# Moving the cut at zero from VectorE to GpSimd, and a quarter of the counting from TensorE to ScalarE, in a graph-convolution kernel

**Profiler page.** The page is one execution under the profiler, slowest core; times in us unless marked ns, Lnnn a source line. Parts: engine busy times, 40 slices in busy tenths (PEclk is TensorE's granted clock), DMA queues, the critical chain, the costliest instruction groups (busy, mean ns, idle before and its releaser), DMA issues.

```text
span 1018.5 us, 9362 instructions
## 1 busy us (share of the span) xinstructions
PE 1003.3 (99%) x3439; PEld 465.4 (46%) x3439; DVE 930.3 (91%) x467; ACT 926.8 (91%) x451; POOL 807.7 (79%) x1076
## 2 busy tenths in 40 slices
PE   8999999999999999999999999999999999999996
PEld 5543444444444444444444444444444444444785
DVE  0899999999999989999998999999899998989994
ACT  6789999989898998989999898998989899899994
POOL 6497989888998978888887897888798798879401
PEclk9999999999999999999999999999999999999998
DMA  9988998889799888979888897988889898898701
GB/s 314 348 291 270 312 310 276 303 279 315 255 319 306 284 280 288 316 243 315 292 285 281 281 313 252 318 290 277 296 268 310 277 296 282 284 315 264 255 6 33
DMA packets 167728, 282.59 MB, mean 277 GB/s; under 512 B 83072, under 2 KB 100096, under 8 KB 167680
## 3 DMA queue, kind: packets, MB, share of 16 engines
q0 software_dynamic: 147456, 269.03, 79.2%
q1 hardware_dynamic: 19648, 12.73, 4.1%
q10 hardware_dynamic: 576, 0.20, 0.1%
HBM read 277.17 MB, written 4.19 MB: 276 GB/s over the span
## 4 chain that ended last, share of the span: by engine, by line
PE 89%; ACT 4%; DVE 3%; issue 3%; DMA 1%; SPq 0%; POOL 0%; POOLq 0%; DVEq 0%
PE acc L594 77%; PE work L579 6%; ACT t_tiles L448 2%; ACT junk L436 1%; DVE a_tiles L340 1%; PE work L566 1%; PE acc L544 1%; ACT a_tiles L427 1%; DVE t_tiles L349 1%; DMA g_sb<-in_x 1%; PE acc L618 1%; PE work L618 1%; PE acc L633 1%; PE work L557 1%; PE acc L604 0%
## 5 line engine op out<-in xcount | busy, mean ns | idle before, releaser
L724 POOL DMA_DIRECT2D a_tiles<-in_adj x1024 | 748.3, 739 | 156.6 <-PE work L579 91.8
L594 PE MATMUL acc<-t_tiles,g_sb 128*128 128x512 f32 x1920 | 842.1, 596 | 2.8 <-ACT t_tiles L448 2.8
L349 DVE STREAM_TRANSPOSE t_tiles<-a_tiles 128x4096 f32<-128x4096 f32 x128 | 568.1, 4438 | 31.1 <-ACT a_tiles L427 30.2
L594 PEld LDWEIGHTS acc<-t_tiles,g_sb 128*128 128x128 f32 x1920 | 360.3, 190 | 460.9 <-issue 455.6
L448 ACT ACTIVATE t_tiles<-t_tiles 128x4096 f32<-128x4096 f32 x128 | 461.8, 3608 | 60.5 <-DVE t_tiles L349 60.5
L427 ACT ACTIVATE a_tiles<-a_tiles 128x4096 f32<-128x4096 f32 x105 | 378.6, 3605 | 0.0
L342 DVE TENSOR_SCALAR a_tiles<-a_tiles 128x4096 f32<-128x4096 f32 x105 | 237.2, 2259 | 1.5 <-DMA a_tiles<-in_adj 1.5
L340 DVE SCALAR_TENSOR_TENSOR a_tiles<-a_tiles 128x4096 f32<-128x4096 f32 x23 | 100.9, 4385 | 27.8 <-DMA a_tiles<-in_adj 27.8
L579 PE MATMUL work<-a_tiles,fold_bf 128*32 128x512 bf16 x960 | 65.4, 391 | 1.3 <-issue 1.3
L702 POOL TENSOR_TENSOR o_sb<-y_sb,mean 128x512 f32<-128x512 f32 x15 | 27.1, 1804 | 37.3 <-DVE var_eps L334 37.0
L579 PEld LDWEIGHTS work<-a_tiles,fold_bf 128*32 128x32 bf16 x960 | 19.8, 94 | 53.0 <-issue 37.8
(11 more groups left out here) (65 smaller groups left out, 180.8 us busy)
## 6 DMA issues: line engine op xcount, KB each, us to landing
a_tiles<-in_adj POOLq DMA_DIRECT2D x1024, 256.0 KB, 4.8
x_sb<-in_x SPq DMA_DIRECT2D x16, 256.0 KB, 2.8
out_dram<-o_sb SPq DMA_DIRECT2D x15, 256.0 KB, 3.4
g_sb<-in_x SPq DMA_DIRECT2D x3, 1024.0 KB, 10.5
g_sb<-in_x SPq DMA_DIRECT2D x4, 256.0 KB, 4.3
out_dram<-o_sb SPq DMA_DIRECT2D x2, 128.0 KB, 2.7
eye_sb<-in_eye ACTq DMA_DIRECT2D x1, 64.0 KB, 3.3
junk<-in_L_gnn_W_proj ACTq DMA_DIRECT2D x1, 64.0 KB, 3.7
```

The lines of the kernel that those rows point to most:

```text
L349: V.transpose(t_tiles[:, k % T_RING, :].rearrange("p (b i r) -> p i b r", i=STRIPS, r=32), a_chunk(k).rearrange("p i (b r) -> p i b r", r= ...
L594: ins = T.matmul(acc[:, g % 2, :], g_sb[:, c, b, :], t_tiles[:, k % T_RING, b * GROUP:(b + 1) * GROUP], start=(c == 0 and b == 0), stop=(c ...
L724: pool.dma_start(a_tiles[32 * q + j:32 * q + 32:4, n % A_RING, :, :], strips[j::4, :, at:at + RUN]).then_inc(a_loaded[n % A_RING], 16)
```

**Timings so far.**

| what | value |
|---|---|
| median of three runs | 1019.89 us (1019.32 to 1020.26) |
| profiled execution, its own time | 1020.3 us |
| its span | 1018.5 us |
| granted TensorE clock, mean | 0.995 |
| TensorE (PE) busy | 1003.3 us, 99% |
| VectorE (DVE) busy | 930.3 us, 91% |
| ScalarE (ACT) busy | 926.8 us, 91% |
| GpSimd (POOL) busy | 807.7 us, 79% |
| GpSimd issuing `adj` transfers, L724 | 1024 of them, 739 ns mean, 748.3 us |
| VectorE transposing a chunk, L349 | 4438 ns |
| VectorE cut and square in one, L340 | 23 of them, 4385 ns |
| VectorE cut alone, L342 | 105 of them, 2259 ns |
| ScalarE square, L427 | 105 of them, 3605 ns |
| ScalarE tanh, L448 | 128 of them, 3608 ns |

**Task.**

```python
sim  = tanh(adj * adj)
filt = sim * (adj > 0)
vals, idx = top_k(filt, 350)                # per row; a row with fewer nonzeros keeps all of them
new_adj = zeros_like(filt).at[rows, idx].set(where(keep, vals, 0.0))
h2   = tanh(x @ W_proj + b_proj)
feat = relu(new_adj @ (h2 @ W_gcn) + b_gcn)
out  = layernorm(x + feat)
```

**Modification.** VectorE cuts and squares the even chunks in one instruction. For the odd chunks GpSimd applies a minimum with the largest float and a maximum with zero in one instruction, between its transfers, and ScalarE squares them. The last slot of each group but the last isn't folded; ScalarE takes Sign of its two squared chunks in SBUF after their transposes, and sums it into `s_count`. GpSimd still issues all the transfers. The end of the kernel takes the new counts into the bound.

```diff
+    by_fold = [not (n % WIDES == WIDES - 1) for n in range(COUNTS)]
+    fold_index = [by_fold[:n].count(True) for n in range(COUNTS + 1)]
...
+        def wait_slot(engine, n):
+            done = n - A_RING + 1
+            if done <= COUNTS and by_fold[done - 1]:
+                engine.wait_ge(folded, fold_index[done])
+            elif done <= COUNTS:
+                engine.wait_ge(s_counted, 2 * (done - fold_index[done]))
+            else:
+                engine.wait_ge(a_counted, 4 * (done - COUNTS))
+            engine.wait_ge(turned, 2 * done)
...
-        on_vector = [k % ON_VECTOR == 0 or k < HEAD or LAST <= k < ALL - 1 and k % 4 != 3 for k in range(ALL)]
+        on_vector = [k % 2 == 0 or k == 1 if k < LAST else k < ALL - 1 and k % 4 != 3 for k in range(ALL)]
...  (VectorE)
             def square(k):
                 a = a_chunk(k)
-                dve.wait_ge(a_loaded[k // 2 % A_RING], 256 * (k // 2 // A_RING + 1))
-                if on_vector[k]:
-                    V.scalar_tensor_tensor(a, a, 0.0, a, ALU.max, ALU.mult).then_inc(squared_v, 1)
-                else:
-                    V.tensor_scalar(a, a, 0.0, None, ALU.max).then_inc(cut_ready, 1)
+                wait_landed(dve, k // 2)
+                V.scalar_tensor_tensor(a, a, 0.0, a, ALU.max, ALU.mult).then_inc(squared_v, 1)
...
+                if on_vector[k]:
+                    square(k)
...
+                elif k % 2 == 0 and k >= 4:
+                    turn(k - 1)
+                    turn(k)
...  (ScalarE)
+            def count_turned(k):
+                at = 2 * (k // 2 - fold_index[k // 2]) + k % 2
+                act.wait_ge(turned, k + 1)
+                S.activation(a_chunk(k), a_chunk(k), ACT.Sign, accum_out=s_count[:, at:at + 1]).then_inc(s_counted, 1)
...
+                elif k % 2 == 1 and k >= 3:
+                    if k > 3:
+                        filter(k - 2)
+                    if not by_fold[k // 2 - 1]:
+                        count_turned(k - 2)
                     square(k)
-                if LAST <= k < ALL - 1:
-                    count_last_group(k)
-                if k >= HEAD:
                     filter(k - 1)
+                    if not by_fold[k // 2]:
+                        count_turned(k - 1)
...  (TensorE)
-                if k % 2 == 1 and 1 < k < LAST:
+                if k % 2 == 1 and 1 < k < LAST and by_fold[k // 2]:
                     fold_slot(k // 2)
...  (GpSimd)
+            def cut(k):
+                a = a_chunk(k)
+                wait_landed(pool, k // 2)
+                wait_squared(pool, k - 1)
+                G.tensor_scalar(a, a, LARGEST, 0.0, ALU.min, ALU.max).then_inc(cut_ready, 1)
+
+            for n in range(ALL_WIDE):
                 if n == 0:
                     pool.wait_ge(x_first_loaded[3], 16)
...
+                if n >= A_RING:
+                    if not on_vector[2 * n - 3]:
+                        cut(2 * n - 3)
+                    wait_slot(pool, n)
+                for dst, src in slot_pieces(n, range(4)):
+                    pool.dma_start(dst, src).then_inc(a_loaded[n % A_RING], 16)
                 g, w = divmod(n, WIDES)
                 if w == 1 and g >= 2:
                     normalise(g - 2)
+            cut(ALL - 1)
```

More of the change, by code:

```diff
@@ L29 @@
 FOLDS = 128 // FOLD_ROWS
-ON_VECTOR = 8
 PRE_BEHIND, G_BEHIND = 2, 7
-HEAD = 3
+LARGEST = 3.4028234663852886e38
 FIRST_TANH = 17
@@ L52, in build @@
     COUNTS = (GROUPS - 1) * WIDES
+    by_fold = [not (n % WIDES == WIDES - 1) for n in range(COUNTS)]
+    fold_index = [by_fold[:n].count(True) for n in range(COUNTS + 1)]
+    BY_ACT = 2 * (COUNTS - fold_index[COUNTS])
+    PER_TWO = 2 * by_fold[:2 * WIDES].count(False)
+    PAIRS = (GROUPS - 1) // 2
+    assert BY_ACT > PAIRS * PER_TWO
     assert CHUNKS % 4 == 0 and GROUPS >= 4
@@ L86, in build @@
         f_count = sb("f_count", [D, COUNTS])
-        bound = sb("bound", [D, 2 + GROUPS - 1])
-        bound_max = sb("bound_max", [D, 1])
-        bound_all = sb("bound_all", [1, 1])
+        s_count = sb("s_count", [D, BY_ACT])
+        bound = sb("bound", [D, 2 + GROUPS - 1 + PAIRS + 1])
+        bound_max = sb("bound_max", [D, 3])
+        bound_all = sb("bound_all", [1, 3])
         over_i = sb("over_i", [1, 1], I32)
@@ L135, in build @@
         folded = sem("folded")
+        s_counted = sem("s_counted")
+        counts_clear = sem("counts_clear")
         f_counted = sem("f_counted")
@@ L172, in build, with wait_landed, slot_pieces @@
         e_f = t_tiles[:, 0:2, :].rearrange("p s n -> p (s n)")[:, 0:N]
+        def wait_slot(engine, n):
[7 more added lines that the diff above has]
+            engine.wait_ge(turned, 2 * done)
+        def wait_landed(engine, n):
+            engine.wait_ge(a_loaded[n % A_RING], 256 * (n // A_RING + 1))
+        def slot_pieces(n, rows):
+            g, w = divmod(n, WIDES)
+            strips = adj[(GROUPS - 1 - g) * GROUP:(GROUPS - g) * GROUP, :].rearrange("(i c) n -> c i n", c=32)
+            return [(a_tiles[32 * q + j:32 * q + 32:4, n % A_RING, :, :],
+                     strips[j::4, :, w * WIDE + q * RUN:w * WIDE + (q + 1) * RUN]) for j in rows for q in (0, 2, 1, 3)]
         def a_chunk(k):
@@ L190, in build @@
         EXACT_STEPS = 2 + 6 * STEP_BITS + 11
[L191 to L196, removed]
+        search_i = sb("search_i", [D, 4], I32)
+        thr_i, cand_i, bit_i, ok_i = (search_i[:, n:n + 1] for n in range(4))
+        kept_count = sb("kept_count", [D, 2])
+        cnt, need = kept_count[:, 0:1], kept_count[:, 1:2]
         def exact_rows(dve, V, moments):
@@ L352, in _ @@
             V.memset(t_tiles[:, T_RING - 1, 0:GROUP // 2], 0.0).then_inc(warm_set, 1)
+            V.memset(f_count[:, :], 0.0).then_inc(counts_clear, 1)
             dve.sem_inc(y_ready, 2)
@@ L355, in _ @@
                 g, c = divmod(k, CHUNKS)
-                square(k)
-                if k < HEAD - 1:
+                if on_vector[k]:
+                    square(k)
+                if k < 2:
                     turn(k)
[L359 to L362, removed]
+                if k == 0:
+                    dve.wait_ge(consts_loaded, 32)
+                    V.tensor_copy(fold_bf[:, :], fold_sb[:, :]).then_inc(fold_ready, 1)
+                if k >= LAST:
                     turn(k - 1)
+                elif k == 2:
+                    turn(2)
+                elif k % 2 == 0 and k >= 4:
+                    turn(k - 1)
+                    turn(k)
                 if c == FINISH_AT and 1 <= g < GROUPS - 1:
@@ L391, in _ @@
             dve.wait_ge(mv_ready, GROUPS - 1)
-            dve.wait_ge(bound_mm, 2)
+            dve.wait_ge(bound_mm, 3)
             V.tensor_reduce(bound[:, 0:2], work[:, 4, 0:CHUNKS * 2].rearrange("p (c t) -> p t c", t=2),
                             AX.X, ALU.add).then_inc(bound_step, 1)
-            V.tensor_reduce(bound[:, 2:], work[:, 4, D:D + COUNTS].rearrange("p (g c) -> p g c", c=WIDES),
+            V.tensor_reduce(bound[:, 2:GROUPS + 1], work[:, 4, D:D + COUNTS].rearrange("p (g c) -> p g c", c=WIDES),
@@ L396, in _ @@
                             AX.X, ALU.add).then_inc(bound_step, 1)
-            dve.wait_ge(bound_step, 2)
-            V.tensor_reduce(bound_max[:, :], bound[:, :], AX.X, ALU.max).then_inc(bound_step, 1)
-            add_half(0)
[L400 to L403, removed]
+            paired = 2 * D + PAIRS * PER_TWO
@@ new lines, in _ @@
+            V.tensor_reduce(bound[:, GROUPS + 1:GROUPS + 1 + PAIRS], work[:, 4, 2 * D:paired]
+                            .rearrange("p (g c) -> p g c", c=PER_TWO), AX.X, ALU.add).then_inc(bound_step, 1)
+            V.tensor_reduce(bound[:, GROUPS + 1 + PAIRS:], work[:, 4, paired:2 * D + BY_ACT], AX.X, ALU.add)\
+                .then_inc(bound_step, 1)
+            dve.wait_ge(bound_step, 4)
+            for t, cols in enumerate((slice(0, 2), slice(2, GROUPS + 1), slice(GROUPS + 1, GROUPS + 2 + PAIRS))):
+                V.tensor_reduce(bound_max[:, t:t + 1], bound[:, cols], AX.X, ALU.max).then_inc(bound_step, 1)
@@ new lines, in _ @@
+            add_half(0)
+            dve.wait_ge(bound_turned, 3)
+            V.tensor_reduce(bound_all[:, :], work[0:1, 0, 0:3 * D].rearrange("p (t d) -> p t d", t=3), AX.X, ALU.max)\
+                .then_inc(bound_step, 1)
+            dve.wait_ge(bound_step, 8)
+            V.tensor_tensor(bound_all[:, 1:2], bound_all[:, 1:2], bound_all[:, 2:3], ALU.add).then_inc(bound_step, 1)
+            dve.wait_ge(bound_step, 9)
+            V.tensor_tensor(bound_all[:, 0:1], bound_all[:, 0:1], bound_all[:, 1:2], ALU.max).then_inc(bound_step, 1)
@@ L404, in _ @@
+            dve.wait_ge(bound_step, 10)
+            V.tensor_scalar(over_i[:, :], bound_all[:, 0:1], TOP + 0.5, None, ALU.is_gt).then_inc(flag_ready, 1)
             add_half(1)
@@ L437, in count_last_group @@
                                  accum_out=a_count[:, c, part:part + 1]).then_inc(a_counted, 1)
+            def count_turned(k):
```

(47 more changed lines are left out.)

**Forecast.** GpSimd was to replace TensorE as the bound: per slot 9.5 issue + 1.0 normalisation + 4.2 cut + 0.7 start = 15.4 us, and 64 x 15.4 + 63 = 1,049 us. It predicted 1,045 us, between 1,003 and 1,160.

**Outcome.** Run time went up by 3.1%.

The changed kernel takes 1051.03 us (1049.51 to 1053.56) against 1019.61 us before: a ratio of 1.031, 95% interval 1.029 to 1.033. It is slower by 31 us. The profiled execution has a span of 1047.7 us, 29.2 us more than before.

The account below looks back on a forecast made before the run.

Parts of the forecast that it names:

- GpSimd becomes the bound, at 15.4 us a slot: GpSimd, per slot: issue, normalisation, cut and start sum to 15.4 us, above TensorE's 14.95, giving 1,049 us.
- The cut was estimated at 4.2 us: GpSimd's new cut of 4096 elements: half of at most about 8.3 us, as it has one input, not two.
- 0.7 us for starting: GpSimd, per slot: 0.7 us added, since the first of two like operations took 0.76 us longer than the second.
- the late count would matter: Fourth slot on ScalarE: its count comes after its tanh and frees its buffer later; GpSimd has no slack; unpriced.
- issuing becomes cheaper once VectorE's own cuts are gone: GpSimd's 16 transfers per slot: 0.59 us each without VectorE's cuts, so issue falls to 9.5 us.
- 15 folds of 1.02 us would be saved on TensorE: TensorE: counting every fourth slot on ScalarE removes 15 us, all on the path; 1,004 us if other engines followed.
- counter-case: GpSimd: a 3.4 us cut without the start leaves it at 13.9 us, TensorE bound, 1,004 us; faster given 0.33.

**Why the time came near the forecast although its main step was wrong.**

The forecast was 1,045 us and the time is 1,051 us, but the mechanism that was priced isn't the one that acted: that the two lie so near each other is luck.

- **That GpSimd becomes the bound, at 15.4 us a slot: wrong.** The cut was estimated at 4.2 us with 0.7 us for starting; it takes 3.61 us in all. With 9.5 us of issue and 1.0 us of normalising GpSimd needs about 14.0 us a slot, less than the 14.95 us that TensorE needed before and the 14.8 us (59.0 / 4) that it needs now. With the counting put back on TensorE and the cut left on GpSimd, the kernel took 1017.07 us, slightly less than before; with the cut taken away and the counting left on ScalarE it still took 1048.3 us.
- **That an operation of GpSimd behind transfers pays 0.7 us for starting: wrong.** It was read from the normalisation, where the first of two like operations takes longer. In the kernel before, that first operation started in 14 of its 15 executions while VectorE was at an instruction that cuts and squares a chunk, and ended about 0.9 us after it; the last met none and took 1.04 us, like its fellow. With the counting put back on TensorE and the cut on GpSimd it started at the end of such an instruction or later in 13 of 15, right behind transfers all the same, and took 1.05 us there. So the 0.7 us were time beside VectorE's instruction, and no charge for starting.
- **The main cause is the late release of the buffer of each counted slot.** In the kernel before, a slot of the ring came free with its fold and its transposes; now every fourth one comes free only when ScalarE has taken the Sign of its odd chunk, in place, behind that chunk's transpose and tanh. From that Sign a loop runs: 16.5 us until the transfers into the freed slot have landed, 37.2 us of VectorE's squares, transposes and one group's finish, 7.5 us of tanh and Sign. It closes in 61.2 us, while TensorE needs 59.0 us for four slots with three folds. TensorE therefore idles about 2 us in each of the 13 middle groups, where before it had hardly waited for anything. The first and the last counted slot cost more: the first group is finished 7.7 us later than before, and the last takes 69.5 us instead of 57.9, since GpSimd waits 16.1 us for the last Sign. Exchanging the tanh and the Sign of that one chunk brought the kernel to 1013.72 us; taking the same counts straight after the squares, free of transpose and tanh, brought it to 1004.63 us. That loop was read from the timeline; that the order of the count decides, and neither its amount nor GpSimd's work, is what the runs show.
- **That the late count would matter was seen, but as a sentence without a price,** and tied to GpSimd having no slack. GpSimd had 5.3 us of it in each of the middle groups, and spent it waiting. The step that was missing is to follow the freed buffer around: landing, every engine's queue in order, release.
- **That issuing becomes cheaper once VectorE's own cuts are gone: right.** It was forecast at 0.59 us a transfer and is 0.602, down from 0.739. Before, three issues that met a cut on VectorE took 3.59 us instead of 1.78. The Trainium skill, "SBUF — State Buffer", section on its two separate sides, says that GpSimd can't write descriptors while VectorE holds their shared ports in a two-port mode; the two traces agree: the issue that met the cut ended within 0.2 us of it.
- **That 15 folds of 1.02 us would be saved on TensorE: right in size, but given back as idle time.** TensorE's busy time fell from 1003.3 to 989.8 us. The forecast's counter-case, 1,004 us if every engine followed, is what the kernel with the early count measures, 1004.63 us. Its condition was a fast cut of 3.4 us; one of 3.61 us came, and the place of the count stood between it and the gain.
- The cut took 3.61 us where 4.2 us were estimated. The Trainium skill, "GPSIMD Engine Reference", section 3.1, gives a body of at most two operations 1.03 cycles an element; an estimate from that page, 4096 x 1.03 / 1.2 GHz, is 3.5 us, and the trace has 3.61.

**What to carry to other kernels.**

When a step that frees a buffer moves to another engine, don't only add up each engine's work: write out the loop from release over transfer, landing and each in-order queue to the next release, and compare it with what the bounding engine needs for the same stretch. A reader that only inspects a buffer (a count, a check) should be placed as soon as its data exist, not behind the steps that follow. An engine that waits isn't the bound: before pricing its added work, see if the work would only fill its waiting.

**What the runs showed of the hardware.**

GpSimd applied a minimum and a maximum in one instruction to 128 x 4096 float32 elements in 3.61 us, while its own tensor-with-tensor multiply takes 1.04 us for 128 x 512: per element 0.88 against 2.03 ns, less than half (any fixed cost weighs more in the smaller one). It took 3.60 to 3.63 us behind transfers and behind other work alike.

Whether that cut and VectorE's one-instruction cut and square would slow each other isn't shown. VectorE's instruction took 4406 ns with the cuts on GpSimd and 4385 before, but the two never ran at the same time: each GpSimd cut waits for the square of the even chunk of its slot, and all 61 ran beside transposes or nothing. GpSimd's operation with two inputs did meet VectorE's instruction in the kernel before (timeline):

```profile
442.57 4.38 DVE L340 SCALAR_TENSOR_TENSOR a_tiles<-a_tiles 128x4096 f32<-128x4096 f32 x1
446.12 1.74 POOL L702 TENSOR_TENSOR o_sb<-y_sb,mean 128x512 f32<-128x512 f32 x1
```

It lasted until about 0.9 us after the end of VectorE's instruction each time: 1.74 us here, where 0.8 us of that were left, 2.33 us where 1.4 us were, and 1.04 us where it met none.
